# States of a recurrent scan: written to a small buffer and moved by GpSimd, body by body

## The edit

Bodies 0 to 30 write their float32 states to `y_body`, two buffers of 16 steps by 16 numbers, in which the numbers of one step are neighbours; `y_lo` is made from there. Once a body's last state is written, GpSimd copies the body into `ys`, in the layout of before. Body 31 writes to `ys` directly. ScalarE waits, at a body's first step, for the copy of the body two before; the users of `ys` wait for the copies that they need.

```diff
@@ -160,6 +160,7 @@
         h_last, gate_last = last[:, 0, :, :], last[:, 1, :, :]
 
 
+        y_body = sb("y_body", [P, 2, STEPS, NH * B])
         y16 = sb("y16", [P, NH * B], F16)
         y_lo = sb("y_lo", [P, NH * B], F16)
         kp = sb("kp", [P, NH * B])
@@ -262,6 +263,7 @@
         xd_ready = sem("xd_ready")
         y16_ready = sem("y16_ready")
         acted = sem("acted")
+        states_moved = sem("states_moved")
         kp_ready = sem("kp_ready")
         lo_ready = sem("lo_ready")
         kp_lo_ready = sem("kp_lo_ready")
@@ -379,6 +381,9 @@
         def state(n):
             return states(n)[:, :, n % span_of(n)]
 
+        def newest(t, i):
+            return y_body[:, i % 2, t, :] if i < BODIES - 1 else state(i * STEPS + t)
+
         def sums(m, j):
             if j < FULL:
                 return states(tile_q(j) * P)[:, m * B + j % B, :]
@@ -539,8 +544,16 @@
                     low_part(j, a)
                 norm_root(j)
                 gate_scale(j)
+            def move_states(i):
+                pool.wait_ge(acted, i * STEPS + STEPS)
+                first = i * STEPS
+                at = first % span_of(first)
+                g.tensor_copy(states(first)[:, :, at:at + STEPS], y_body[:, i % 2, :, :].rearrange("p t r -> p r t")).then_inc(states_moved, 1)
+
             for i in range(FIRST_DECAY):
                 for p in range(STEPS):
+                    if p == 1 and i > 0:
+                        move_states(i - 1)
                     tiles_at(work, p, i + AHEAD)
 
             def readout(u, n, e, active, alone=False):
@@ -589,13 +602,14 @@
                     g.tensor_tensor(r_diff, r_act[:, e, 0, :], r_act[:, e, 1, :], ALU.subtract).then_inc(r_diff_ready, 1)
                     g.tensor_tensor(r_base, r_act[:, e, 1, :], now, ALU.add).then_inc(r_base_ready, 1)
 
+            move_states(FIRST_DECAY - 1)
             pool.wait_ge(h_ready, NT)
             pool.wait_ge(gate_scaled, NT)
             pool.wait_ge(k_cols_free, 1)
-            for t in range(STEPS):
-                body_readouts(readout, t, FIRST_READ)
-            for i in range(FIRST_READ + 1, BODIES):
+            for i in range(FIRST_READ, BODIES):
                 for t in range(STEPS):
+                    if t == 0:
+                        move_states(i - 1)
                     body_readouts(readout, t, i)
             rest_of_readouts(readout)
 
@@ -685,7 +699,9 @@
                 act.wait_ge(pre_ready, i * STEPS + (t + 1))
                 pre = PRE[t % 2][:, r, :, t // 2, :]
                 a_.activation(y16[:, :].rearrange("p (m b) -> p m b", m=NH), pre, ACT.Tanh, scale=back).then_inc(y16_ready, 1)
-                a_.activation(state(i * STEPS + t).rearrange("p (m b) -> p m b", m=NH), pre,
+                if t == 0 and 1 < i < BODIES - 1:
+                    act.wait_ge(states_moved, i - 1)
+                a_.activation(newest(t, i).rearrange("p (m b) -> p m b", m=NH), pre,
                               ACT.Tanh, scale=back).then_inc(acted, 1)
                 a_.activation(kp[:, :].rearrange("p (m b) -> p m b", m=NH), pre, ACT.Copy, scale=keep_scale
                               ).then_inc(kp_ready, 1)
@@ -1093,7 +1109,7 @@
             def scan(t, i, r):
                 n = i * STEPS + (t + 1)
                 dve.wait_ge(acted, n)
-                v.tensor_tensor(y_lo[:, :], state(i * STEPS + t), y16[:, :],
+                v.tensor_tensor(y_lo[:, :], newest(t, i), y16[:, :],
                                 ALU.subtract).then_inc(lo_ready, 1)
                 dve.wait_ge(kp_ready, n + 1)
                 if i < FIRST_DECAY:
@@ -1183,6 +1199,7 @@
 
             def carry_in(n):
                 dve.wait_ge(keeps_set, 2)
+                dve.wait_ge(states_moved, n // STEPS + 1)
                 if n < L - HALF:
                     dve.wait_ge(sigma_ready, n // P * PER_ROW)
                 else:
@@ -1191,6 +1208,8 @@
 
             def one_row(j, m):
                 row, before = sums(m, j), 0.0
+                if m == 0 and j % B == 0:
+                    dve.wait_ge(states_moved, (tile_q(j) + 1) * B)
                 if j >= B:
                     if m == 0:
                         dve.wait_ge(sigma_ready, (j - B) * NH + NH)
@@ -1199,12 +1218,14 @@
 
             def two_rows(q, k):
                 dve.wait_ge(carried, 1)
+                dve.wait_ge(states_moved, (q + 1) * P // STEPS)
                 row = k % NH * B + k // NH * 2
                 both = states(q * P)[:, row:row + 2, :].rearrange("p r t -> p (r t)")
                 v.tensor_tensor_scan(both, keep_rows[:, :], both, 0.0, ALU.mult, ALU.add).then_inc(sigma_ready, 2)
 
             def two_halves(late, k):
                 dve.wait_ge(carried, 2 + late)
+                dve.wait_ge(states_moved, BODIES - 1 if late else (L - HALF) // STEPS)
                 if late:
                     dve.wait_ge(lo_ready, L + 1)
                 both = sums(k % NH, FULL + late * B // 2 + k // NH)
```

## The computation

```python
def res_step(prev, xt):                       # 512 steps, one after another; H = 256, 8 in the batch
    new = jnp.tanh(xt + prev @ W_res.T)
    new = LEAK * new + (1.0 - LEAK) * prev    # LEAK = 0.95
    return (new, new)
_, res_states = jax.lax.scan(res_step, h0, xin)
res_states = jnp.swapaxes(res_states, 0, 1)
reservoir_out = readout(res_states)           # layer norm, projection, gelu
...
return reservoir_out * gate + ssm_out * (1.0 - gate)
```

## The kernel as it stood

| | us |
|---|---|
| median of three runs | 608.33 |
| span of the profiled execution | 606.7 |
| TensorE busy | 565.8 |
| VectorE busy | 518.9 |
| ScalarE busy | 432.4 |
| GpSimd busy | 202.3 |

### Profiler output for the unedited kernel

The page is one execution under the profiler, slowest core; times in us unless marked ns, Lnnn a source line. Parts: engine busy times, 40 slices in busy tenths (PEclk is TensorE's granted clock), DMA queues, the critical chain, the costliest instruction groups (busy, mean ns, idle before and its releaser), DMA issues.

```text
span 606.7 us, 28900 instructions
## 1 busy us (share of the span) xinstructions
PE 565.8 (93%) x11372; PEld 465.7 (77%) x11372; DVE 518.9 (86%) x2287; ACT 432.4 (71%) x2266; POOL 202.3 (33%) x430
## 2 busy tenths in 40 slices
PE   6888788899999999999999999999999999999973
PEld 2555455788888888889888888888888888998862
DVE  6789987799988889888999999999778888889975
ACT  4687685577777777777777777777758677777764
POOL 2546355011100001110111111011100689898886
PEclk8999999999999999999999999999999999999997
DMA  6000000000000000000000000000000300000001
GB/s 221 2 2 1 2 1 2 3 4 4 4 3 4 3 4 3 3 4 4 4 4 4 4 4 4 4 3 4 2 4 2 73 19 18 19 21 16 20 15 31
DMA packets 8631, 8.33 MB, mean 14 GB/s; under 512 B 944, under 2 KB 7088, under 8 KB 8496
## 3 DMA queue, kind: packets, MB, share of 16 engines
q1 hardware_dynamic: 8208, 5.51, 3.3%
q10 hardware_dynamic: 288, 0.99, 0.5%
HBM read 3.35 MB, written 2.10 MB: 9 GB/s over the span
## 4 chain that ended last, share of the span: by engine, by line
PE 62%; POOL 24%; issue 9%; ACT 2%; DVE 1%; DMA 1%; POOLq 0%; SPq 0%; ACTq 0%
PE PS L1533 21%; PE PS L1583 14%; POOL prob_lo L498 4%; POOL r_dev L566 4%; PE PS L1554 4%; PE PS L1544 3%; POOL ln_small L576 3%; PE PS L1485 2%; PE PS L1492 2%; PE PS L1486 2%; PE PS L1548 2%; PE PS L1540 2%; POOL k L589 2%; PE PS L1460 2%; POOL k L552 2%
## 5 line engine op out<-in xcount | busy, mean ns | idle before, releaser
L687 ACT ACTIVATE y<-PS 128x16 f16<-128x16 f32 x512 | 93.7, 183 | 123.4 <-PE PS L1548 112.4
L1096 DVE TENSOR_TENSOR y_lo<-ys,y 128x16 f16<-128x16 f32 x512 | 97.2, 190 | 47.5 <-ACT ys L688 38.1
L1583 PE MATMUL PS<-ballast,ident 128*128 128x440 f16 (+7 forms) x614 | 135.8, 295 | 0.0
L1533 PE MATMUL PS<-y_lo,res_hi 128*128 128x8 f16 x2048 | 129.0, 169 | 3.5 <-DVE y_lo L1096 1.8
L1533 PE MATMUL PS<-y,res_hi 128*128 128x8 f16 x2048 | 127.4, 168 | 0.8 <-ACT y L687 0.7
L1533 PEld LDWEIGHTS PS<-y,res_hi 128*128 128x128 f16 x2048 | 96.4, 96 | 39.2 <-ACT y L687 19.2
L1533 PE MATMUL PS<-y,res_lo 128*128 128x8 f16 x2048 | 123.5, 166 | 0.0
L503 POOL TENSOR_TENSOR small<-small,minus_half 128x2 f32<-128x2 f32 x32 | 25.0, 782 | 291.5 <-DVE y_lo L1096 255.5
L688 ACT ACTIVATE ys<-PS 128x16 f32<-128x16 f32 x512 | 98.8, 193 | 0.0
L690 ACT ACTIVATE kp<-PS 128x16 f32<-128x16 f32 x512 | 98.4, 192 | 0.0
L1533 PEld LDWEIGHTS PS<-y_lo,res_hi 128*128 128x128 f16 x2048 | 85.8, 96 | 6.8 <-DVE y_lo L1096 5.4
(11 more groups left out here) (239 smaller groups left out, 1468.0 us busy)
## 6 DMA issues: line engine op xcount, KB each, us to landing
ys<-in_x SPq DMA_DIRECT2D x8, 256.0 KB, 8.4
out<-gate_all SPq DMA_DIRECT2D x24, 64.0 KB, 1.5
mats<-in_mats ACTq DMA_DIRECT2D x1, 709.0 KB, 5.1
last<-h_all SPq DMA_DIRECT2D x4, 128.0 KB, 2.7
last<-gate_all SPq DMA_DIRECT2D x4, 128.0 KB, 2.5
out<-last SPq DMA_DIRECT2D x16, 32.0 KB, 1.9
rows<-in_rows ACTq DMA_DIRECT2D x1, 257.5 KB, 7.7
wall<-in_wall SPq DMA_DIRECT2D x1, 256.0 KB, 4.9
```

Of the source, the lines that this page charges most:

```text
L687: a_.activation(y16[:, :].rearrange("p (m b) -> p m b", m=NH), pre, ACT.Tanh, scale=back).then_inc(y16_ready, 1)
L1096: v.tensor_tensor(y_lo[:, :], state(i * STEPS + t), y16[:, :], ALU.subtract).then_inc(lo_ready, 1)
L1533: t_.matmul(dst[:, m, :], wts[:, k, m * P:m * P + P], st[:, k * B:k * B + B], start=False, stop=False, skip_group_check=True)
L1583: t_.matmul(at[:, 0:size], ident16[:, :], ballast[:, 0:size], start=False, stop=True, skip_group_check=True)
```

## Expected

The prediction took the loop of ScalarE, VectorE and TensorE, mostly 512 successive scan steps, to bound the kernel. 608.3 - 2.5 (shorter y_lo) + 4 (attention copies) + 2 (readout copies) gave about 612 us, predicted 612.0, between 604.5 and 619.0.

## Timing with the edit

Run time went up by 1.9%.

The changed kernel took 621.88 us (median of four runs, 617.85 to 635.32) against 608.75 us before (607.89 to 611.18): ratio 1.0187, 95% interval 1.014 to 1.0234. The profiled execution spans 622.0 us, 15.3 us more than before.

A forecast was written before the change was run, and what follows sets the result against it.

The forecast's parts named there:

- ScalarE gains nothing: Scan steps: removing the 512-byte stride saves ScalarE no time, since strided ys takes 193 ns and contiguous kp 192 ns.
- The term: Scan steps: VectorE's y_lo gains at most 20 ns on 512 steps, 10 us; a quarter counted, 2.5 us saved.
- they get in each other's way: Attention bodies: GpSimd's copy holds back y_lo and kp_lo by 0.3 us, 24 times, 7 us; 4 us counted.
- Seven copies beside the readouts: Readouts, GpSimd busy 53.7 of 60 us: seven copies cost up to 4 us, of which 2 counted.
- The waits for the copies themselves: Waits for finished copies should be idle, because the next use of a body is several steps later.

## Review

### Why the prediction was wrong

The prediction was 612.0 us in a range of 604.5 to 619.0, slower with a chance of 0.59. The direction came true, the size did not: 621.88 us, above the range.

The scan runs in 32 bodies of 16 steps: 0 to 23 carry pieces of the attention, 25 to 31 the readouts. In each step VectorE makes two small operands for TensorE: y_lo (the low part of the state) and kp_lo (the low part of the carry). The border is the step that leads from one body to the next. The main cause is GpSimd's copy of a finished body (128x256 numbers, 0.62 us). Started as soon as the last state is written, it holds VectorE's kp_lo, a tensor_tensor with both inputs in SBUF, at 0.59 us instead of 0.17, and lengthens the step at each of 23 borders by 0.37 to 0.41 us, of which TensorE stands still for 0.2 to 0.3 us; beside the readouts it holds y_lo twice and puts GpSimd's own work back. Behind some of these stalls the granted clock of TensorE fell from 1.00 to 0.50, from 2.4 to 1.2 GHz. With the same buffer, the copies of bodies 0 to 23 started only after kp_lo, and none beside the readouts, the kernel took 603.54 us, ratio 0.9898 (0.9839 to 0.9958). The profiled execution adds up as follows, in us against before:

```
buffer, bodies 0 to 23 (328.28 without copies, 334.69 before)           -6.4
24 borders, 23 of them 0.37 to 0.41 above the kernel without copies     +9.4
two falls of the clock in attention bodies (1.2 and 4.7)                +5.9
bodies 26 and 27, where the clock fell in the readouts                  +4.5
the rest of bodies 24 to 31                                             +0.9
ahead of the first step and behind the last                             +1.0
sum (622.0 against 606.7)                                              +15.3
```

Step by step:

- "ScalarE gains nothing": wrong. The state's 193 ns was held against the 192 ns of kp, which is another operation (a scaled copy, not a tanh). The right comparison is the same tanh to neighbouring numbers: 178 ns. With y_lo's 180 to 175 ns in the attention bodies that makes 20 ns a step, nearly all of it on the path; without any copies the kernel took 602.97 us, 6.2 us less than before. The term was 2.5 us, 3.9 us too small.
- "they get in each other's way" (a copy and VectorE's y_lo or kp_lo): right in mechanism, too small. The 0.5 to 0.7 us for a copy held (0.62), and kp_lo is what it hits. But 4 us had been counted as if it happened to little over half of the bodies for 0.3 us; it happened to all but the last, for 0.37 to 0.41 us, 9.4 us in all. The order was readable in the change: GpSimd waits for the same event as y_lo, so its copy is already running when kp_lo is due.
- It is where an operation's inputs lie that matters. With kp_lo of the last step made by a scalar_tensor_tensor with one input from PSUM, the copy in place, it took 0.23 us and the border step 0.89 us. In the same profile the next scalar_tensor_tensor, which makes `xd` from two inputs in SBUF, was held instead, at 0.68 us against 0.38. The Trainium skill, "SBUF — State Buffer", section "Who interferes with whom", states that a VectorE instruction with two SBUF inputs contends with a GpSimd instruction that reads SBUF, that one with at most one SBUF input, outside VectorE's two-port modes, does not, and that issue order decides which of the two is blocked. By that rule, the traces agree: 0.59 us for the tensor_tensor and 0.68 us for `xd`, both started behind the copy, and 0.23 us for the operation with an input in PSUM.
- Seven copies beside the readouts, counted at 2 us: right in place, too small. Only 0.9 us is spread over these bodies; 4.5 us lies in two bodies in which the clock fell.
- The step that failed is a term that the prediction does not have: the clock of TensorE. It priced a stall as the time that it lasts, and so put what follows a stall at nothing, without a reason. In the profiled execution the falls of the clock cost 10.4 of the 15.3 us (at most: the 4.5 us of bodies 26 and 27 also hold what the copies cost there by themselves). With every copy started after kp_lo, which took the border stalls away and left those in the readouts, the kernel took 607.54 us in one run and 619 to 621 us in three.
- Without the falls the profile would stand 4.9 us above before, and 3.5 us were forecast. That these are near each other is luck: the buffer was put 3.9 us too low and the border stalls 5.4 us too low, and the two misses nearly cancel.

How firmly the stall is tied to the fall: in two profiles with the border stalls there were three falls behind 46 such borders, each within 2 us, and none elsewhere in the attention bodies. In four profiles without the stall there was none, though the steps were as dense. The mean granted clocks of all runs say the same: with the 24 early copies alone it was below 0.98 in six of ten runs, against one of 13 of the kernel before beside them and none of the eight runs without any copy or with the copies only behind kp_lo and not beside the readouts. In the readouts all four profiles with copies there show a fall in bodies 26 and 27, and of the four without (before among them) none does. But a short stall does not always bring a fall, nor is a copy needed for one: TensorE idles for some 0.4 us at the start of body 25 in all eight profiles, and a fall followed once, in a kernel with no copy there. With the border stall there but filled with products of zeros there was no fall behind 23 borders, which could be chance; that the stalls bring falls on is well supported, that the filling prevents them is not shown. Why some stalls do it and others of the same length do not stays open, and so does why some executions stay at half clock for far longer than others. The Trainium skill, "TensorE: Matmul & The Clock Gate", section "What's actually happening", says that the throttled level is the default and that activity releases it. The traces agree in showing just these two levels, 0.50 and 1.00, with the falls in the attention bodies behind a lull.

The waits for the copies themselves, which had been taken as idle, were so in the attention bodies: with 24 copies started after kp_lo, and the waits for them, bodies 0 to 23 are as long as with no copies at all (328.37 and 328.28 us).

### What to carry to other kernels

Before work is moved to an idle GpSimd, see which VectorE operations are due when it starts, and start it behind the last one that the critical loop needs; here waiting for another semaphore, which starts the copy 0.29 us later, took 0.37 to 0.41 us off each of 23 borders. Price a new stall of TensorE not by its length alone but also by what the work behind it costs at half clock, and look at the granted clock of several runs, since one profile may hold no fall. And if a move is split into a layout that suits the writer and a copy for the reader, time each half alone: here the first brought 6.2 us, and the copies cost about three times that, until they were put elsewhere.

### What the runs showed of the hardware

- A float32 tanh of 128x16 to addresses 512 bytes (in the last quarter 256) apart takes ScalarE 193 ns, to neighbouring ones 178 ns; VectorE's read of the same numbers 180 against 175 ns.
- A GpSimd copy of 128x256 float32 numbers, read 64 bytes apart and written in runs of 16, takes 0.61 to 0.63 us, 31 times alike (up to 0.74 us where it starts behind kp_lo). It held a tensor_tensor and a scalar_tensor_tensor with two SBUF inputs, which did not end before it did (0.59 us instead of 0.17, 0.68 us instead of 0.38), and did not hold a scalar_tensor_tensor with one PSUM input (0.23 us).
- The granted clock fell to 0.50 within 2 us of an idle time of TensorE of 0.2 us in a stretch that was else fully busy, and stayed there for 3 to 4 us in two cases and over 13 us in a third, with TensorE busy throughout. Most such idle times brought no fall: three in 46 did.
